# Feed-forward first product emptied by ACT with a bias column instead of by DVE with one addition

## The chip, the cores and the metric

The kernel runs on one core of a Trainium2 chip. The metric is the device time of one execution in microseconds. The kernel before took 4379.8 us, the median of 3 runs (4377.31 to 4386.19).

## What is computed

Two layers over eight batches of 1024 tokens with 256 features, all in float32. Layer 0 adds to x a causal attention with 16 heads of 16 and a mixture of 8 experts with one chosen for each token. Layer 1 adds an attention whose queries are scaled by a learned metric, and a feed-forward part. The change touches the feed-forward part alone:

```python
def _L1_ffn_ref(x, W_exp, b_exp, up_weights, up_bias, down_weights, W_con, b_con, down_bias):
    h = jnp.einsum('bsd,dh->bsh', x, W_exp) + b_exp          # 256 -> 1024
    h = butterfly(h, up_weights, D_HIDDEN)                   # linear, 10 stages
    h = jax.nn.gelu(h + up_bias, approximate=False)
    h = butterfly(h, down_weights, D_HIDDEN)                 # linear, 10 stages
    y = jnp.einsum('bsh,hd->bsd', h, W_con) + b_con
    return y + down_bias
```

Both butterflies are linear, and the kernel folds them into the two matrices and the first bias once, in its first 360 us. What is left for each token is: a product with a 256x1024 matrix, a bias, a gelu, a product with a 1024x256 matrix, and a bias.

## The kernel before, in words

**Blocks and periods.** A block is one batch in one layer (`BLOCKS`, lines 45 to 48: 16 of them, layers mostly in turn). A block's attention is done in four periods of four heads each, so there are 64 periods. In a period PE computes 12 (layer 0) or 16 (layer 1) groups of four score tiles of keys by queries (`score`, line 901, 128x512 at most), ACT takes the exponential of each (line 1106), and PE multiplies with the values (`product`, line 920). A second set of products (`max`, line 933) serves to find each query's maximum, one period ahead; DVE reduces each (line 1250).

**Work between.** All else is done in the gaps of this: normalisation, projections for queries and keys (`qk`, lines 992, 1139, 1143, 1479), values, the metric (`met1`, `met2`, lines 1029, 1037, 1161, 1168), routing and experts (line 981), the gathering of expert results (line 1713) and their addition (`combine`, line 1468), the output projection, and the feed-forward part.

**The feed-forward part.** A layer-1 block is cut into four quarters of 256 tokens. For each, four `ffn1` steps make two tiles of 128 hidden units by 256 tokens in one PSUM bank (line 1045), DVE adds the bias and writes them to `hid` in SBUF (line 1550), one gelu on ACT goes over all 128x2048 elements in place (line 1173), and `ffn2` multiplies with the second matrix (line 1055), after which DVE adds to the accumulator (line 1557). There are 8 x 4 x 4 = 128 `ffn1` steps and 32 gelus. The bias `bexp` has one column for each tile of hidden units, so a partition has one value. It is made by DVE in the fold, before the first block of layer 1 (line 1610).

**Banks.** PSUM has 8 banks: 2 for scores, 3 for maxima, 1 for the product with the values, and 2 "fill" banks that all steps between share in turn (line 56). Before PE writes a bank again it waits for the one who emptied it: `act_exp` for scores, `dve_max` for maxima, `act_fill` or `dve_fill` for fill banks (`freed`, line 650).

**Order.** The order of all work is written ahead by a planner in the program (`Desk`, line 396). It holds streams of steps with due times, one clock for each engine, and a table of costs in us: `PE_COST` (line 209) for PE and `AFTER` (line 213) for what follows on other engines. It puts the next step by due time, as the clocks and free banks allow (`begin`, `put`, `run`). All five engine programs then walk the same list, so that a cost in `AFTER` moves steps on all engines. `SIGNALS` (line 580) names the semaphores that each step raises; `Order` (line 610) counts them, and the waits are made from these counts. The engines run their own lists in order: an instruction that waits holds all behind it.

```python
    "ffn1": [("dve", 0.7)], "ffn2": [("dve", 0.7)],
```

Of the kernel before, what the change touches and what calls it, by code (L numbers as in the profile page):

```python
# [13 lines left out]
ALU = mybir.AluOpType  # L14
# [3 lines left out]
P = 128  # L18
# [13 lines left out]
QUARTER = 256  # L32
# [168 lines left out]
def width_of(kind, args):  # L201
# [13 lines left out]
    "o_turn": [("act", 0.6)], "up_turn": [("act", 0.6)], "max_turn": [("dve", 1.4)],  # L215
    "fold": [("act", 0.6)], "fold_bias": [("dve", 0.2)], "high": [("act", 1.6), ("dve", 1.9)], "high_bias": [("dve", 1.5)],
    "router": [("dve", 0.25)], "expert": [("dve", 0.45)], "met1": [("act", 0.69)], "met2": [("act", 0.69), ("dve", 0.5)],
    "ffn1": [("dve", 0.7)], "ffn2": [("dve", 0.7)],
    "ln_stats": [("dve", 0.82)], "ln_var": [("dve", 1.4)], "ln_rstd": [("pool", 1.65)], "ln_apply": [("dve", 1.0)],
    "ln_bias": [("pool", 4.5)], "hy_clip": [("dve", 0.75)], "hy_square": [("dve", 1.05)],  # L220
    "hy_a": [("dve", 0.2), ("pool", 1.65)], "hy_b": [("dve", 0.7), ("pool", 1.65)],
# [338 lines left out]
def signals(kind, args):  # L560
# [36 lines left out]
    "o_x0": [("pool_x0", 1)], "o_add": [("dve_out", 1)],  # L597
    "expert": [("pe_fill", 1), ("dve_fill", 1)],
    "met1": [("pe_fill", 1), ("act_fill", 1)], "met2": [("pe_fill", 1), ("act_fill", 1), ("dve_metric", 1)],
    "ffn1": [("pe_fill", 1), ("dve_fill", 1)], "gelu": [("act_gelu", 1)], "ffn2": [("pe_fill", 1), ("dve_fill", 1)],  # L600
    "fly": [], "fold": [("pe_fill", 1), ("act_fill", 1)], "fold_bias": [("pe_fill", 1), ("dve_fill", 1)],
    "high": [("act_high", 1), ("dve_high", 1)], "high_bias": [("dve_high", 2 * HIGH + 1)],
    "up_turn": [("pe_fill", 1), ("act_fill", 1)],
# [160 lines left out]
def pairs(v, n=2):  # L764
    return v.rearrange("p (t n) -> p t n", t=n)
# [325 lines left out]
def scalar_program(act, c, o):  # L1091
# [3 lines left out]
    for at, (kind, args, i, pieces) in enumerate(o.stages):  # L1095
# [4 lines left out]
        if kind == "score":  # L1100
            n, hq, kt, j = args
            c0, step_ = first_col(n, hq, kt), n_score // QH
            act.wait_ge(s["pe_scores"], n_score + 1)
            if j == 0 and step_ >= 2:
                act.wait_ge(s["pe_product"], step_ - 1)
            act.activation(c.prob[step_ % 2][:, j, c0:HALF], c.score[n_score % N_SCORE][:, c0:HALF], ACT.Exp,  # L1106
                           scale=SCALE).then_inc(s["act_exp"], 1)
            n_score += 1
        elif kind == "product":
            n, hq, kt = args  # L1110
            if kt < key_tiles(n, hq) - 1:
                continue
            act.wait_ge(s["pe_product"], o.after("pe_product", *("product", *args)))
            if (n, hq) != (0, 0):
                was = (n, 0) if hq == 1 else (n - 1, 1)
                act.wait_ge(s["pe_fill"], o.after("pe_fill", "heads", *was))
            act.copy(c.headsT[:], c.pv[:]).then_inc(s["act_pv"], 1)
        elif kind in ("ln_turn", "hy_turn"):
            bi, t2 = args
            dst = c.srcT[bi % 2] if kind == "hy_turn" or layer_of(bi) == 0 else c.normT  # L1120
            act.wait_ge(s["pe_fill"], o.after("pe_fill", kind, *args))
            act.copy(dst[:, :, 2 * t2 * P:(2 * t2 + 2) * P].rearrange("p c (t n) -> p t c n", t=2),
                     bank[:].rearrange("p (t c n) -> p t c n", t=2, c=2)).then_inc(s["act_fill"], 1)
        elif kind == "values" and layer_of(args[0]) == 1:
            bi, t2 = args
            act.wait_ge(s["pe_fill"], o.after("pe_fill", "values", bi, t2))
            if bi < 4 and t2 == 0:
                act.wait_ge(s["pool_const"], POOL_CONSTS)
            act.copy(c.values[bi % 2][:, 2 * t2:2 * t2 + 2, :, 0:HS],
                     bank[:].rearrange("p (t h d) -> p t h d", t=2, h=H)).then_inc(s["act_fill"], 1)  # L1130
        elif kind == "qk":
            n, half = args
            quad = n % NQ
            k0 = 64 if n % 2 == 0 else 0
            act.wait_ge(s["pe_fill"], o.after("pe_fill", "qk", n, half))
            if layer(n) == 0:
                if half == 0 and n:
                    act.wait_ge(s[f"stack_in{(n - 1) % SLOTS}"], 192 * ((n - 1) // SLOTS + 1))
                act.activation(c.part[0][:, half * HALF:(half + 1) * HALF], bank[:], ACT.Identity,
                               bias=c.b0qk[:, quad:quad + 1]).then_inc(s["act_hi"], 1)  # L1140
            else:
                act.wait_ge(s["pool_lo"], o.so_far("pool_lo", at))
                act.copy(c.rest[k0:k0 + 64, :], bank[k0:k0 + 64, :]).then_inc(s["act_fill"], 1)
        elif kind == "tile_turn":
            act.wait_ge(s["pe_fill"], o.after("pe_fill", "tile_turn", *args))
            act.copy(c.xT_tile[:].rearrange("p c n -> p (c n)"), bank[:, 0:KC * P]).then_inc(s["act_fill"], 1)
        elif kind == "route_a":
            act.wait_ge(s["dve_route"], o.after("dve_route", "route_a", *args))
            act.activation(c.logit[:], c.lwork[:], ACT.Exp).then_inc(s["act_route"], 1)
        elif kind == "hy_c":  # L1150
            act.wait_ge(s["dve_hy"], o.before("dve_hy", 4, "hy_c", *args) + 1)
            act.activation(c.small[:, 8, :], c.small[:, 6, :], ACT.Ln).then_inc(s["act_ln"], 1)
        elif kind == "o_turn":
            act.wait_ge(s["pe_fill"], o.after("pe_fill", "o_turn", *args))
            act.copy(c.turned[:], bank[:]).then_inc(s["act_fill"], 1)
        elif kind == "met1":
            bi, half, mt = args
            if (half, mt) == (0, 0):
                act.wait_ge(s["dve_bm1"], 1)
            act.wait_ge(s["pe_fill"], o.after("pe_fill", "met1", *args))  # L1160
            act.activation(c.hidden()[:, mt, :], bank[:], ACT.Tanh, bias=c.bm1[:, mt:mt + 1]).then_inc(s["act_fill"], 1)
        elif kind == "met2":
            bi, half, pair = args
            if bi > 2 and (half, pair) == (0, 0):
                was = max(b for b in range(bi) if layer_of(b) == 1)
                act.wait_ge(s["dve_fill"], o.after("dve_fill", "qk", NQ * was + NQ - 1, 1))
            act.wait_ge(s["pe_fill"], o.after("pe_fill", "met2", *args))
            act.activation(c.metric[:, pair, half * HALF:(half + 1) * HALF], bank[:], ACT.Tanh,
                           bias=c.bm2[:, pair:pair + 1]).then_inc(s["act_fill"], 1)
        elif kind == "gelu":  # L1170
            bi, q = args
            act.wait_ge(s["dve_fill"], o.after("dve_fill", "ffn1", bi, q, 3))
            act.activation(c.hid[:], c.hid[:], ACT.Gelu).then_inc(s["act_gelu"], 1)
        elif kind == "fold":
            chain, b2 = args
            act.wait_ge(s["pe_fill"], o.after("pe_fill", "fold", *args))
            rows = (c.up, c.wcon)[chain]
            act.copy(rows[:, 2 * b2:2 * b2 + 2, :], bank[:].rearrange("p (h d) -> p h d", h=2)).then_inc(s["act_fill"], 1)
        elif kind == "high":
            chain, st, g = args  # L1180
            if chain == UP:
                act.wait_ge(s["act_fill"], o.after("act_fill", "fold", UP, 3))
            else:
                act.wait_ge(s["weights_fly"], 16 * FLY_WEIGHTS)
                act.wait_ge(s["dve_bcon"], 1)
            if o.before("dve_high", 1, "high", *args):
                act.wait_ge(s["dve_high"], o.before("dve_high", 1, "high", *args))
            for k, (x, y, f) in enumerate(high_pairs(c, chain, st, g)):
                t = c.fly_t[0].rearrange("p (k d) -> p k d", k=4)
                act.activation(t[:, 2 * k, :], y, ACT.Identity, scale=f[1])  # L1190
                m = act.activation(t[:, 2 * k + 1, :], x, ACT.Identity, scale=f[2])
            m.then_inc(s["act_high"], 1)
        elif kind == "up_turn":
            hp, = args
            act.wait_ge(s["pe_fill"], o.after("pe_fill", "up_turn", hp))
            act.copy(c.wexp[:, :, 2 * hp * P:(2 * hp + 2) * P].rearrange("p c (t n) -> p t c n", t=2),
                     bank[:].rearrange("p (t c n) -> p t c n", t=2, c=2)).then_inc(s["act_fill"], 1)
# [33 lines left out]
def vector_program(dve, c, o):  # L1231
# [9 lines left out]
    for at, (kind, args, i, pieces) in enumerate(o.stages):  # L1241
# [300 lines left out]
        elif kind == "met2":  # L1542
# [1 line left out]
            g = c.metric[:, pair, half * HALF:(half + 1) * HALF]  # L1544
            dve.wait_ge(s["act_fill"], o.after("act_fill", "met2", *args))
            dve.tensor_scalar(g, g, 0.1, c.eta[:, pair:pair + 1], ALU.mult, ALU.add).then_inc(s["dve_metric"], 1)
        elif kind == "ffn1":
            bi, q, hp = args
            dve.wait_ge(s["pe_fill"], o.after("pe_fill", "ffn1", *args))
            dve.tensor_tensor(c.ffn_hidden()[:, 2 * hp:2 * hp + 2, :], pairs(bank[:]),  # L1550
                              over(c.bexp[:, 2 * hp:2 * hp + 2], (P, 2, QUARTER)), ALU.add).then_inc(s["dve_fill"], 1)
        elif kind == "ffn2":
            bi, q = args
            view = c.acc[bi % 2][:, 2 * q:2 * q + 2, :]
# [269 lines left out]
```

## Time and profile before

| | us |
|---|---|
| median of 3 runs | 4379.8 |
| lowest, highest | 4377.31, 4386.19 |
| the profiled execution | 4397.9 |
| its span, first to last instruction | 4396.2 |
| busy: PE, DVE, ACT, POOL | 4036.5, 2955.8, 2351.4, 830.8 |

The profile is of one execution. Durations, waits and the chain of waits below are of that one, which took 18.1 us more than the median. PE is TensorE, DVE is VectorE, ACT is ScalarE, POOL is GpSimd, SP is SyncE; PEld is PE's load of weights. L12 is line 12 of the kernel. A busy PE is not PE at its peak, since matmuls are pipelined. "Idle before, releaser" is the time an engine stood before an instruction and what ended it.

### The profile page before, as it was taken

What the parts mean: (1) busy time and instruction counts of PE and PEld (TensorE: products, weight loads), DVE (VectorE), ACT (ScalarE), POOL (GpSimd) and SP (SyncE); (2) the same over time, 40 slices, a digit from 0 to 9 for tenths busy, and PEclk for the clock granted to TensorE, in tenths of its full rate; (3) what the DMA queues carried; (4) which work ended last, traced back from release to release, by engine and by line L of the source; (5) the groups of instructions that cost most, each with busy time, mean ns of one, the idle gap of its engine ahead of it and who ended that gap; (6) DMA issues with size and microseconds to landing.
All of it is one profiled execution on the core that took longest, in us unless ns stands there. A gap on an engine that the chain in (4) does not pass through costs nothing.

```text
span 4396.2 us, 60337 instructions
## 1 busy us (share of the span) xinstructions
PE 4036.5 (92%) x21728; PEld 1894.8 (43%) x21728; DVE 2955.8 (67%) x6255; ACT 2351.4 (53%) x4437; POOL 830.8 (19%) x921
## 2 busy tenths in 40 slices
PE   5788999989999899998899989999889998999997
PEld 3333544335443444434444344443444344444442
DVE  5786567765776657776577656776567765776773
ACT  1345455544556445564455654556446654555665
POOL 4442211212110121202211022121211112110000
PEclk8799999999999999999999999999999999999999
DMA  6453232342213422333223332133223333211210
GB/s 178 105 136 64 74 68 42 66 91 56 30 43 71 86 37 39 57 68 77 36 39 51 69 74 38 35 56 75 69 32 49 61 76 66 28 36 15 32 23 10
DMA packets 173690, 259.63 MB, mean 59 GB/s; under 512 B 32592, under 2 KB 98384, under 8 KB 172112
## 3 DMA queue, kind: packets, MB, share of 16 engines
q1 hardware_dynamic: 167248, 238.98, 28.9%
q0 software_dynamic: 6144, 16.79, 1.5%
q8 instruction: 173, 2.83, 0.3%
q14 instruction: 125, 1.02, 0.1%
HBM read 108.60 MB, written 44.83 MB: 35 GB/s over the span
## 4 chain that ended last, share of the span: by engine, by line
PE 70%; DVE 10%; DMA 7%; issue 5%; POOL 3%; SPq 3%; ACT 2%; POOLq 0%; DVEq 0%; ACTq 0%
PE pv L920 15%; PE score L901 14%; PE max L933 12%; PE fill L1055 5%; DVE maxes L1250 5%; PE fill L992 4%; PE fill L1045 4%; PE fill L1021 2%; PE fill L1029 2%; PE fill L981 2%; PE fill L1037 2%; ACT prob L1106 2%; DMA moved<-sorted_y,place 2%; DMA x_tile<-sorted_x 1%; PE fill L1000 1%
## 5 line engine op out<-in xcount | busy, mean ns | idle before, releaser
L1106 ACT ACTIVATE prob<-score 128x512 f32<-128x512 f32 (+3 forms) x3584 | 1844.1, 552 | 1420.5 <-PE score L901 1402.9
L1250 DVE TENSOR_REDUCE maxes<-max 128x1 f32<-128x512 f32 (+3 forms) x3584 | 2049.1, 625 | 615.1 <-PE max L933 395.3
L933 PE MATMUL max<-kstack,qstack 96*128 96x512 bf16 (+3 forms) x3584 | 1140.2, 365 | 194.1 <-DVE maxes L1250 178.7
L901 PE MATMUL score<-qstack,kstack 99*128 99x512 bf16 (+3 forms) x3584 | 1195.6, 365 | 40.6 <-ACT prob L1106 30.3
L920 PE MATMUL pv<-prob,values 128*17 128x512 f32 (+3 forms) x7168 | 882.4, 565 | 33.4 <-POOL prob L1658 31.2
L901 PEld LDWEIGHTS score<-qstack,kstack 99*128 99x128 bf16 x3584 | 333.5, 98 | 807.5 <-ACT prob L1106 558.9
L933 PEld LDWEIGHTS max<-kstack,qstack 96*128 96x128 bf16 x3584 | 347.2, 99 | 704.6 <-DVE maxes L1250 441.6
L1658 POOL TENSOR_SCALAR_AFFINE_SELECT prob<-prob 128x512 f32<-128x512 f32 x256 | 166.3, 650 | 1109.0 <-ACT prob L1106 1107.9
L1055 PE MATMUL fill<-wcon,hid 128*128 128x256 f32 x1024 | 272.0, 398 | 0.0
L920 PEld LDWEIGHTS pv<-prob,values 128*17 128x17 f32 x7168 | 119.6, 96 | 340.8 <-issue 246.3
L1045 PE MATMUL fill<-normT,wexp 128*128 128x256 f32 x1024 | 257.9, 381 | 8.3 <-DVE rest L1479 8.3
L1672 POOL TENSOR_SCALAR part<-rest 128x512 bf16<-128x512 f32 x128 | 80.1, 626 | 866.7 <-DVE rest L1491 861.1
L936 PE MATMUL max<-causal,ident_bf 128*128 128x128 bf16 x1024 | 225.9, 226 | 0.0
L1055 PEld LDWEIGHTS fill<-wcon,hid 128*128 128x128 f32 x1024 | 201.8, 199 | 50.2 <-issue 10.2
L1045 PEld LDWEIGHTS fill<-normT,wexp 128*128 128x128 f32 x1024 | 188.8, 190 | 50.1 <-issue 12.6
L1668 POOL TENSOR_TENSOR rest<-rest,part 128x512 f32<-128x512 f32 x64 | 74.2, 1159 | 564.9 <-DVE part L1498 564.9
L1674 POOL TENSOR_TENSOR part<-rest,part 128x512 bf16<-128x512 f32 x128 | 148.6, 1161 | 10.7
L992 PE MATMUL fill<-srcT,w0qk 128*128 128x512 f32 x256 | 142.1, 645 | 2.5 <-DVE rest L1491 1.0
L981 PE MATMUL fill<-w_tile,xT_tile 128*128 128x256 f32 x480 | 136.2, 409 | 0.0
L992 PE MATMUL fill<-srcT,w1qk 128*128 128x512 f32 x256 | 130.6, 606 | 1.5 <-DVE hid L1550 1.4
L936 PEld LDWEIGHTS max<-causal,ident_bf 128*128 128x128 bf16 x1024 | 102.5, 100 | 60.1 <-issue 7.9
L1029 PE MATMUL fill<-normT,wm 128*128 128x512 f32 x256 | 120.0, 599 | 0.0
(185 smaller groups left out, 3337.1 us busy)
## 6 DMA issues: line engine op xcount, KB each, us to landing
qstack<-part SPq DMA_DIRECT2D x384, 128.0 KB, 6.1
kstack<-part SPq DMA_DIRECT2D x384, 128.0 KB, 6.5
w_tile<-in_expert_w SPq DMA_DIRECT2D x120, 384.0 KB, 3.1
x_tile<-sorted_x SPq DMA_DIRECT2D x120, 128.0 KB, 3.1
sorted_y<-y_tile SPq DMA_DIRECT2D x120, 128.0 KB, 1.7
acc<-in_x SPq DMA_DIRECT2D x8, 1024.0 KB, 5.5
x_scratch<-acc SPq DMA_DIRECT2D x32, 256.0 KB, 2.0
acc<-x_scratch SPq DMA_DIRECT2D x8, 1024.0 KB, 4.8
```

What stands on the lines that cost most here:

```text
L901: pe.matmul(c.score[n_score % N_SCORE][:, c0:HALF], c.kstack[slot][0:SROWS + MROWS, j, kt * P:(kt + 1) * P], c.qstack[slot][0:SROWS + MROW ...
L920: m = pe.matmul(c.pv[32 * j:32 * j + VC, c0:HALF], c.values[bi % 2][:, kt, QH * quad + j, :], c.prob[o.rank["score", (n, hq, kt, 3)] // QH ...
L933: m = pe.matmul(bank[:, 0:width], c.qstack[slot][0:SROWS, j, t * P:(t + 1) * P], c.kstack[slot][0:SROWS, j, half * HALF:half * HALF + widt ...
L936: m = pe.matmul(bank[:, width - P:width], c.ident_bf[:], c.causal[:], start=False, stop=True)
L981: m = pe.matmul(bank[:, 0:D], c.xT_tile[:, k, :], c.w_tile[:, k, :], start=(k == 0), stop=(k == KC - 1))
L992: m = pe.matmul(bank[:], c.wqk[L][:, i, quad, :], c.srcT[bi % 2][:, i, half * HALF:(half + 1) * HALF], start=(i == 0), stop=last)
L1029: m = pe.matmul(bank[:], c.wm1[:, i, mt * P:(mt + 1) * P], c.normT[:, i, half * HALF:(half + 1) * HALF], start=(i == 0), stop=last)
L1045: m = pe.matmul(bank[:, i * QUARTER:(i + 1) * QUARTER], c.wexp[:, k, (2 * hp + i) * P:(2 * hp + i + 1) * P], c.normT[:, k, q * QUARTER:(q ...
L1055: m = pe.matmul(bank[:, half * D:(half + 1) * D], c.ffn_hidden()[:, ht, half * P:(half + 1) * P], c.wcon[:, ht, :], start=(ht == 0), stop= ...
L1106: act.activation(c.prob[step_ % 2][:, j, c0:HALF], c.score[n_score % N_SCORE][:, c0:HALF], ACT.Exp, scale=SCALE).then_inc(s["act_exp"], 1)
L1250: dve.tensor_reduce(c.maxes[n % 2][:, half, j, t:t + 1], c.max[n_max % N_MAX][:, 0:width], AX, ALU.max, negate=True).then_inc(s["dve_max"], 1)
L1658: pool.affine_select(out=view, in_=view, compare_op=ALU.is_ge, fill=0.0, base=0, pattern=[[0, QH], [1, P]], channel_multiplier=-1).then_in ...
```

## The change

ACT empties the bank of `ffn1` with two activations (Identity, bias from a column of `bexp`), one for each tile of 128x256, in place of DVE's one addition over 128x512. The planner's cost and the semaphores go with it, and the gelu waits for ACT's own count. Before the first quarter's first pair ACT waits for the bias vector.

```diff
-    "ffn1": [("dve", 0.7)], "ffn2": [("dve", 0.7)],
+    "ffn1": [("act", 0.95)], "ffn2": [("dve", 0.7)],
...
-    "ffn1": [("pe_fill", 1), ("dve_fill", 1)], "gelu": [("act_gelu", 1)], "ffn2": [("pe_fill", 1), ("dve_fill", 1)],
+    "ffn1": [("pe_fill", 1), ("act_fill", 1)], "gelu": [("act_gelu", 1)], "ffn2": [("pe_fill", 1), ("dve_fill", 1)],
...
+        elif kind == "ffn1":
+            bi, q, hp = args
+            act.wait_ge(s["pe_fill"], o.after("pe_fill", "ffn1", *args))
+            if (q, hp) == (0, 0):
+                act.wait_ge(s["dve_high"], o.after("dve_high", "high_bias"))
+            for k in range(2):
+                m = act.activation(c.ffn_hidden()[:, 2 * hp + k, :], bank[:, k * QUARTER:(k + 1) * QUARTER], ACT.Identity,
+                                   bias=c.bexp[:, 2 * hp + k:2 * hp + k + 1])
+            m.then_inc(s["act_fill"], 1)
         elif kind == "gelu":
             bi, q = args
-            act.wait_ge(s["dve_fill"], o.after("dve_fill", "ffn1", bi, q, 3))
+            act.wait_ge(s["act_fill"], o.after("act_fill", "ffn1", bi, q, 3))
             act.activation(c.hid[:], c.hid[:], ACT.Gelu).then_inc(s["act_gelu"], 1)
...
-        elif kind == "ffn1":
-            bi, q, hp = args
-            dve.wait_ge(s["pe_fill"], o.after("pe_fill", "ffn1", *args))
-            dve.tensor_tensor(c.ffn_hidden()[:, 2 * hp:2 * hp + 2, :], pairs(bank[:]),
-                              over(c.bexp[:, 2 * hp:2 * hp + 2], (P, 2, QUARTER)), ALU.add).then_inc(s["dve_fill"], 1)
```

## Rows read from the trace of the kernel before

In the views by stretch the columns are: start and end of the stretch, its length, then the busy time (and instructions) of PE, PEld, DVE, ACT and POOL, the granted clock, the DMA share and GB/s.

**Rows 1.** the page of the profile: busy time of each engine, and the granted clock.

```profile
PE 4036.5 (92%) x21728; PEld 1894.8 (43%) x21728; DVE 2955.8 (67%) x6255; ACT 2351.4 (53%) x4437; POOL 830.8 (19%) x921
...
PEclk8799999999999999999999999999999999999999
```

**Rows 2.** the page's chain of work that ended last, by engine.

```profile
PE 70%; DVE 10%; DMA 7%; issue 5%; POOL 3%; SPq 3%; ACT 2%; POOLq 0%; DVEq 0%; ACTq 0%
```

**Rows 3.** line 1550 alone: min/median/max ns, then waits (us, times).

```profile
L1550 DVE TENSOR_TENSOR hid<-fill,bexp x128: 668/686/693, 543.8 to 4223.8; 128x512 f32<-128x512 f32 x128
...
  PE fill L1045: 43.1, 50
...
  PEld fill L992: 4.0, 8
```

**Rows 4.** groups of instructions, shapes apart: count, busy us, mean ns, idle before.

```profile
L1106 ACT ACTIVATE prob<-score 128x512 f32<-128x512 f32 x2816 | 1569.4, 597 | 1067.4 <-PE score L901 1053.0
...
L1106 ACT ACTIVATE prob<-score 128x256 f32<-128x256 f32 x256 | 93.3, 384 | 130.6 <-PE score L901 129.8
...
L1173 ACT ACTIVATE hid<-hid 128x2048 f32<-128x2048 f32 x32 | 61.1, 1910 | 0.7 <-DVE hid L1550 0.3
...
L1139 ACT ACTIVATE part<-fill,b0qk 128x512 bf16<-128x512 f32 x64 | 44.0, 687 | 70.4 <-PE fill L992 68.2 <-DMA kstack<-part 2.2
...
L1173 ACT ACT_TABLE_LOAD x32 | 41.1, 1283 | 0.6
...
L1190 ACT ACTIVATE hid<-wcon,high_w 128x256 f32<-128x256 f32 x12 | 6.0, 502 | 3.9 <-DVE wcon L1587 3.9
```

**Rows 5.** busy us of each engine in three attention periods with feed-forward work.

```profile
2176.40:2231.80 55.40, 53.41 (x299) 27.05 (x297) 46.24 (x81) 28.88 (x56) 11.55 (x15) 1.00 0.25 30
2231.80:2301.80 70.00, 67.43 (x366) 31.89 (x365) 50.16 (x97) 43.26 (x74) 2.94 (x3) 1.00 0.28 54
2301.80:2381.90 80.10, 79.73 (x416) 40.29 (x416) 60.68 (x132) 44.66 (x77) 21.73 (x18) 0.96 0.21 34
```

**Rows 6.** the same view of three short stretches.

```profile
2086.90:2112.40 25.50, 25.50 (x99) 15.33 (x98) 5.60 (x11) 10.87 (x20) 4.96 (x6) 1.00 0.10 28
2184.20:2188.70 4.50, 3.31 (x18) 0.90 (x11) 4.07 (x9) 4.46 (x4) 2.93 (x3) 1.00 0.00 0
2326.40:2330.90 4.50, 4.50 (x33) 4.24 (x34) 1.29 (x2) 4.46 (x4) 3.66 (x1) 0.84 0.89 130
```

**Rows 7.** timeline around one gelu: start us, duration us, engine, line, form.

```profile
2183.22 0.69 DVE L1550 TENSOR_TENSOR hid<-fill,bexp 128x512 f32<-128x512 f32 x1 [0.17 <-PE fill L1045]
...
2183.89 1.28 ACT L1173 ACT_TABLE_LOAD   x1
...
2185.46 3.68 DVE L1250 TENSOR_REDUCE maxes<-max 128x1 f32<-128x512 f32 x6 [0.39 <-PE max L933]
...
2186.80 0.39 PE L933 MATMUL max<-kstack,qstack 96*128 96x512 bf16 x1 [0.21 <-DVE maxes L1250]
```

**Rows 8.** the chain in order of time: start us, us, what; four pieces.

```profile
631.56 0.61 DVE hid L1550
...
2185.20 0.23 PE max L933
...
2185.46 3.09 DVE maxes L1250 x5
...
3764.08 0.61 DVE hid L1550
```

**Rows 9.** busy us of each engine in two repeats of eight periods.

```profile
2231.80:2766.70 534.90, 502.96 (x2709) 236.90 (x2708) 361.36 (x763) 290.82 (x547) 94.08 (x99) 0.95 0.30 55
2766.70:3296.80 530.10, 494.65 (x2709) 232.87 (x2708) 361.08 (x763) 290.60 (x547) 94.07 (x99) 0.97 0.30 55
```

**Rows 10.** timeline where the largest of these stalls of PE ends.

```profile
2140.70 0.88 DVE L1468 SCALAR_TENSOR_TENSOR acc<-moved,gates,acc 128x256 f32<-128x256 f32 x2 [9.23 <-DMA moved<-sorted_y,place]
...
2142.24 0.50 PE L933 MATMUL max<-kstack,qstack 96*128 96x384 bf16 x1 [6.68 <-DVE maxes L1250]
```

## The prediction

> **What bounds the kernel now.** I read the busy table first: PE is busy 92% of the span, DVE 67%, ACT 53%, and the granted clock stands at nine tenths or more in all slices but the first two [rows 1]. The chain that ended last says the same in another way: 70% of it is PE, 10% DVE and only 2% ACT [rows 2]. The reader is to see that the change touches neither the matmuls nor their number. It moves work between two engines that both have room, so it can only pay or cost through moments in which PE waits for one of them.
>
> Then the line itself. The addition at line 1550 runs 128 times at 0.686 us (median), and in 50 cases DVE had been idle before it, 43.1 us in all, waiting for PE. Almost nobody waits for it: the largest entry is 4.0 us in 8 waits [rows 3]. In attention periods that hold feed-forward work DVE is busy 46.24 of 55.40, 50.16 of 70.00 and 60.68 of 80.10 us, ACT 28.88, 43.26 and 44.66, while PE is busy 53.41, 67.43 and 79.73 [rows 5]. So ACT has more room than DVE in each, but PE fills the periods.
>
> Last, the places where PE does stop. Around a gelu ACT is shut to the scores for a table load of 1.283, the gelu of 1.910 and a table load back, some 4.5 us [rows 4]; in the stretch from 2184.2 ACT is busy 4.46 of 4.50 us and PE only 3.31 [rows 6]. The timeline shows what PE does there: with both score banks full it multiplies for the maxima, and DVE takes six of them in 3.68 us, 0.61 each; PE waits 0.21 us before one of these products [rows 7]. In the chain of waits the same spot reads "DVE maxes x5, 3.09 us", where one max product of PE is worth 0.23 when DVE does not set the pace [rows 8]. That is where a gain or a loss of this change must arise.
>
> **What it removes.** 128 additions of 0.684 us are 87.5 us of DVE time, almost all beside PE's work. What of it lies on the path I take from the chain in order of time: it passes through line 1550 eleven times, 0.60 or 0.61 us each, the first at 631.56 and the last at 3764.08 [rows 8]. 11 x 0.61 = **6.7 us**, behind a run of maxima each time. Bounds: nothing, if the max run next to it simply waits for PE instead; and 18.9 us if in addition each of the 32 gelu stretches starts with DVE ahead by one maximum and PE thus turns one DVE-paced max (0.61) into one at its own pace (0.23): 6.7 + 32 x 0.38 = 18.9. I take 6.7, since the chain shows these and no others. The head-of-line wait for PE (43.1 us) goes from DVE's queue, where maxima stood behind it, to ACT's, where exponentials stand behind it and PE waits for their score banks.
>
> **What it adds.** Two activations of 128x256 from PSUM with a bias column, 256 in all. No such row exists. The exponential of that shape without a bias column takes 0.384; the bias column costs what the 512-wide Identity takes above the 512-wide exponential, 0.687 - 0.597 = 0.090; so 0.474 each, 0.948 a pair [rows 4]. Bounds: 2 x 0.384 = 0.77 below, and 2 x 0.502 = 1.00 above, from the Identity with a scale column of line 1190 [rows 4]. ACT gets 128 x 0.948 = 121 us and goes from 2351 to about 2473 us, 56% of the span; DVE falls to about 2868. Neither becomes the bound. The 64 Identities of line 1139 have no table load in their group [rows 4], so I add none.
>
> The Trainium skill (ScalarE: Activation LUTs, What ACT_TABLE_LOAD costs) puts an activation with a column bias at 280 ns + 0.833 ns per element and lets neighbours overlap by 93 ns; as an estimate that makes a pair 0.89 us, and the sum below would be 0.5 us lower by it.
>
> Of the 32 groups of four pairs, the last pair stands directly ahead of a gelu. The shut time of ACT grows there from 4.5 us by up to 0.948. In the stretch read, PE is idle (4.50 - 3.31) / 4.50 = 26% [rows 6]; at that rate each costs 0.948 x 0.26 = 0.25 us, 32 of them **8.0 us**. Bounds: nothing, because in the stretch from 2326.4 PE is busy 4.50 of 4.50 with a gelu running [rows 6]; and 0.948 x (0.61 - 0.23) / 0.61 = 0.59 us each, 18.9 in all, if every added moment goes by DVE's pace of maxima.
>
> The other 96 pairs stand in stretches like that of the metric products, which ACT already empties in the same way (activations of 128x512 with a bias column among them) and where PE is busy 25.50 of 25.50 us [rows 6]. I cost them at **nothing**: two score banks, three max banks and the next fill pieces cover them. If that cover is gone, each costs at most the longer hold of the fill bank, 0.948 - 0.684 = 0.26 us, 25 us for 96.
>
> **Waits and queues.** The gelu's wait for DVE becomes a wait for ACT itself; it was worth 0.3 us in all [rows 4]. One wait is added, for the bias vector before the first pair of quarter 0; that vector is long made. No DMA moves, and SP and POOL issue the same instructions. PE's waits for a free fill bank now look at ACT's count where a feed-forward product was the last user.
>
> **The order.** The table of costs changes from DVE 0.7 to ACT 0.95, and the planner lays out all five engines' programs by it, so many instructions change places from the first feed-forward part on. What this is worth can't be read from any row; a scale for it is that two repeats of the same eight periods take 534.90 and 530.10 us [rows 9], 4.8 apart. I take 0 and keep 5 us to each side of a case for it.
>
> **The sum.** The profiled execution took 4397.9 us in all, 4396.2 of it the span. 4397.9 - 6.7 + 8.0 = 4399.2. It stands 18.1 us above the median of the three timed runs, 4379.8; taken off, the forecast is **4381 us**. A measurement of this kernel can tell about 0.2%, 8.8 us, from no change, so this is "same".
>
> **Rivals.**
> - **DVE's relief pays in full (0.27).** The 18.9 us of the upper bound come in and ACT's longer shut time is covered. For it: DVE is at 83% in the period from 2176.4 [rows 5] and in the chain with 10% against ACT's 2% [rows 2]. Against: few wait for line 1550 [rows 3]. 4379.8 - 18.9 = 4361.
> - **The gelu shut time decides (0.25), slower.** Place: the last pair of each of 32 groups; price: 0.59 us each, 18.9 us, with no relief of DVE, 4379.8 + 18.9 = 4399; with the whole 0.948 lost it would be 4410. It decides as soon as a gelu costs more than (6.7 + 8.8) / 32 = 0.48 us. For it: PE is already idle there and the chain goes by DVE's maxima. Against: the stretch where PE stays full. The Trainium skill (ScalarE: Activation LUTs, Rules for kernel authors) says that additions belong on VectorE rather than ScalarE. In engine time the rows side with it, 0.684 against 0.948, but they give no more of a stall than the price above.
> - **The new order moves a large stall (0.08 each way).** At 2140.70 a gather is late: DVE stands 9.23 us at line 1468, the maxima behind it wait, and PE stands 6.68 us [rows 10]. Five of the repeats have such a stall. If the new order clears them, 5 x 6.68 = 33 us go, 4346; if it makes as many more, 4413. For it: only the order decides where this falls. Against: the gather and stack due times are not edited.
>
> **How the numbers follow.** The forecast has 0.32, the rivals 0.27, 0.25, 0.08 and 0.08. Faster by over 0.2%: 0.27 + 0.08 = 0.35; within: 0.32; slower: 0.25 + 0.08 = 0.33. The likeliest case by itself spans 4372 to 4388. As cases of both signs hold most of the chance, the range reaches over them: from 4361 less 5, 4356, to 4409, close to the whole loss at the gelus; outside it are mainly the two cases of the large stall.
>
> **What would show it.** Right: ACT's groups of the new line read some 0.47 us each x256, ACT is busy about 2473 and DVE about 2868 us, PE's busy time stands within 10 us, and the gelu stretches last 0.2 to 0.3 us longer, with one more max product in some. The eleven chain pieces of line 1550 are gone and nothing of the new line has taken their place. Wrong: line 1250's waits for PE shrink by 20 us or more together with the span (relief), or PE's waits before maxima grow near each gelu by 0.5 us (shut time), or the stalls at line 1468 differ in number (order). A pair well above 1.00 us, or table loads at the new line, would make the price itself wrong.

## The result: slower by 37 us

| | before | after |
|---|---|---|
| median of 4 runs each, us | 4383.0 (4377.3 to 4386.7) | 4420.2 (4418.9 to 4425.4) |
| ratio to before, 95% interval | | 1.0088, 1.0071 to 1.0106 |
| profiled execution, us | 4397.9 (span 4396.2) | 4419.2 (span 4417.3) |

The forecast was 4381 us with a range from 4356 to 4409, so the result lies outside it. The median of before has one run more than the 4379.8 us above. The profiled execution of before is 15 us above its median and that of after is not, so the two traces differ by 21 us, not 37.

From the page of after, busy time and the chain by engine; they answer to [rows 1, 2]:

```profile
PE 4028.7 (91%) x21728; PEld 1887.0 (43%) x21728; DVE 2869.9 (65%) x6127; ACT 2443.3 (55%) x4693; POOL 830.8 (19%) x921
...
PE 71%; DVE 9%; DMA 7%; issue 5%; ACT 3%; POOL 2%; SPq 2%; POOLq 0%; DVEq 0%; ACTq 0%
...
L1176 ACT ACTIVATE hid<-fill,bexp 128x256 f32<-128x256 f32 x256 | 107.3, 470 | 86.3 <-PE fill L1045 86.3
```

What the change does directly is there: DVE lost 86 us as forecast, ACT gained 92 where 121 were forecast, PE did the same matmuls. These busy times do not show where 37 us went. The new line alone, in the view of one line (as [rows 3]):

```profile
L1176 ACT ACTIVATE hid<-fill,bexp x256: 465/472/476, 539.7 to 4242.2; 128x256 f32<-128x256 f32 x128
...
  PE fill L1045: 86.3, 126
...
  PEld fill L1045: 2.6, 3
```

Hardly any engine waits for it; 2.6 us is the largest entry. Around the gelu of [rows 7] the timeline reads:

```profile
2183.80 0.84 ACT L1176 ACTIVATE hid<-fill,bexp 128x256 f32<-128x256 f32 x2 [0.27 <-PE fill L1045]
...
2184.53 0.49 ACT L1106 ACTIVATE prob<-score 128x384 f32<-128x384 f32 x1
...
2185.04 1.28 ACT L1182 ACT_TABLE_LOAD   x1
...
2186.74 3.68 DVE L1259 TENSOR_REDUCE maxes<-max 128x1 f32<-128x512 f32 x6
...
2187.48 0.39 PE L933 MATMUL max<-kstack,qstack 96*128 96x512 bf16 x1 [0.36 <-DVE maxes L1259]
```

The pair takes 0.84 us, an exponential lies between it and the table load, and DVE takes six maxima as before. But the chain of waits, which went through DVE's maxima here [rows 8], now goes through ACT:

```profile
2184.18 0.47 ACT hid L1176
...
2186.33 1.91 ACT hid L1182
...
2188.26 1.28 ACT L1106
```

It touches line 1176 in nine places, 5.1 us in all, and takes in a whole gelu in seven; the chain of before took in one. That alone is no price: in the trace of experiment 1 below, whose time did not change, line 1176 has 6.1 us of the chain. The busy time by period shows where to look for the loss; this is the view of [rows 5], for the same periods and the one that follows them:

```profile
2176.90:2230.20 53.30, 51.62 (x290) 25.43 (x289) 43.05 (x74) 32.62 (x66) 10.26 (x15) 1.00 0.25 31
2230.20:2300.50 70.30, 69.74 (x380) 34.80 (x378) 45.30 (x78) 45.12 (x80) 5.96 (x7) 1.00 0.28 51
2300.50:2387.10 86.60, 78.79 (x410) 37.42 (x409) 62.90 (x143) 47.38 (x84) 19.63 (x16) 0.98 0.21 34
2387.10:2450.40 63.30, 57.59 (x303) 19.83 (x301) 44.38 (x81) 38.08 (x71) 4.51 (x5) 0.95 0.31 63
```

The last period of before, in the same view:

```profile
2381.90:2441.30 59.40, 57.06 (x301) 19.30 (x300) 45.08 (x83) 38.56 (x72) 5.33 (x6) 0.97 0.37 70
```

The first is 2.1 us shorter than before, the second the same; the third is longer by 6.5 us (80.10 before) and the fourth by 3.9. In the third PE stands idle 7.8 us against 0.4. The third period's instruction counts differ (410 for 416 on PE, 143 for 132 on DVE): steps have changed places. The fourth period is longer in all five repeats (by 3.3 to 6.0 us, from one first score product to the next), the third in four of them (by 5.3 to 7.8), and the first sixteen periods together are 9 us shorter than before (1160.8 us from the start for 1170.0).

**First stall: a load late in its queue.** The chain of waits of after, in order of time:

```profile
2295.51 0.59 SPq L828
...
2296.15 5.76 DMA acc<-in_x
...
2301.94 2.71 DVE stats L1291 x8
2304.65 1.20 DVE maxes L1259 x2
...
2305.89 1.21 PE max L933 x2
```

The timeline of the same spot:

```profile
2301.94 2.71 DVE L1291 BATCH_NORM_STATS2 stats<-acc 128x6 f32<-128x256 f32 x8 [7.10 <-DMA acc<-in_x]
...
2305.29 0.40 PE L933 MATMUL max<-kstack,qstack 96*128 96x512 bf16 x1 [4.44 <-DVE maxes L1259]
```

The chain of before at its place:

```profile
2288.79 5.56 DMA acc<-in_x
...
2294.37 0.07 DVE stats L1282
```

The reader is to see one DMA of nearly the same length (5.56 and 5.76 us), issued 7.4 us later, each time counted from the start of its own trace. In the new order the load of the next block stands behind three stores of turned maxima (line 828) on SP's queue, and those wait for the last steps of a chain on DVE. In the order of before it stood ahead of them. DVE's statistics (`ln_stats`) wait for the load, the maxima stand behind the statistics in DVE's program, and PE stands behind the maxima.

**Second stall: the first expert tile.** Issues on POOL and SP in the timeline of after, and PE's first product of the tile:

```profile
2377.15 1.09 POOL L1702 DMA_INDIRECT sorted_x<-tok,place  x1 [2.28 <-DVE tile_ex L1464]
...
2390.25 0.60 SPq L823 DMA_DIRECT2D kstack<-part  x1
2391.26 0.97 POOL L1702 DMA_INDIRECT sorted_x<-tok,place  x1 [5.34 <-issue]
...
2403.91 0.66 PE L975 MATMUL fill<-ident,x_tile 128*128 128x128 f32 x2 [5.04 <-DMA x_tile<-sorted_x]
```

Of before:

```profile
2368.50 1.09 POOL L1698 DMA_INDIRECT sorted_x<-tok,place  x1 [5.19 <-DVE tile_ex L1455]
...
2379.39 0.97 POOL L1698 DMA_INDIRECT sorted_x<-tok,place  x1 [2.13 <-issue]
...
2386.34 0.41 PE L975 MATMUL fill<-ident,x_tile 128*128 128x128 f32 x2 [1.64 <-DMA x_tile<-sorted_x]
```

Eight indirect scatters took 11.9 us from first to last and now take 15.1. The new order lets SP send the twelve copies of the query and key stacks (lines 822 and 823) in the middle of them, from 2383.19 to 2390.85, and the last scatter is issued only behind these, at 2391.26. It then takes 8.40 us to land, against 2.41 before, while the copies are under way; experiment 7 holds them back. The tile that PE reads next stands behind the copies in SP's program, yet SP is done with their issue by 2390.85: the tile waits for the last scatter. The first scatter is late as well, 76.7 us into its period against 66.7. The chain of waits of after at this place:

```profile
2391.26 8.40 DMA sorted_x<-tok,place
...
2400.88 2.90 DMA x_tile<-sorted_x
```

and of before:

```profile
2379.39 2.41 DMA sorted_x<-tok,place
```

Before, the tile was issued 3.6 us after the last scatter's issue (at 2383.03), now 9.6 us after it.

Over the whole execution, in the view of waits (us, times, longest), before:

```profile
PE max L933 <- DVE maxes L1250: 178.7, 257, 8.6
...
POOL sorted_x L1698 <- issue: 41.0, 56, 6.5
...
DVE stats L1282 <- DMA acc<-in_x: 21.7, 6, 5.6
...
PE fill L975 <- DMA x_tile<-sorted_x: 15.7, 11, 3.5
```

and after:

```profile
PE max L933 <- DVE maxes L1259: 189.3, 255, 8.6
...
POOL sorted_x L1702 <- issue: 52.5, 56, 6.5
...
PE fill L975 <- DMA x_tile<-sorted_x: 36.9, 10, 5.3
...
DVE stats L1291 <- DMA acc<-in_x: 30.5, 6, 7.1
```

PE waits 10.6 us more for maxima and 21.2 more for tiles. The theory is that both stalls come from the order, not from the engine that does the addition; the rival is that ACT's shut time at the gelus, which the chain now passes through, costs what was feared. Experiments 1 and 2 separate them.

### The profile page after: what moved, and what is told of

It reads as the page before. It is cut to its first block, busy times and chain, and to the rows that moved or that the text cites. A ratio compares the mean times of both kernels' runs of the same rounds, so it can differ in the third digit from the quotient of the medians.

```text
span 4417.3 us, 60465 instructions
## 1 busy us (share of the span) xinstructions
PE 4028.7 (91%) x21728; PEld 1887.0 (43%) x21728; DVE 2869.9 (65%) x6127; ACT 2443.3 (55%) x4693; POOL 830.8 (19%) x921
## 4 chain that ended last, share of the span: by engine, by line
PE 71%; DVE 9%; DMA 7%; issue 5%; ACT 3%; POOL 2%; SPq 2%; POOLq 0%; DVEq 0%; ACTq 0%
PE pv L920 16%; PE score L901 14%; PE max L933 12%; PE fill L992 5%; PE fill L1055 5%; PE fill L1045 4%; DVE maxes L1259 4%; PE fill L1021 2%; PE fill L1029 2%; PE fill L981 2%; PE fill L1037 2%; ACT prob L1106 2%; DMA moved<-sorted_y,place 1%; POOL sorted_x L1702 1%; PE fill L1000 1%
## 5 line engine op out<-in xcount | busy, mean ns | idle before, releaser
L933 PE MATMUL max<-kstack,qstack 96*128 96x512 bf16 (+3 forms) x3584 | 1135.1, 366 | 205.8 <-DVE maxes L1259 189.3
L1176 ACT ACTIVATE hid<-fill,bexp 128x256 f32<-128x256 f32 x256 | 107.3, 470 | 86.3 <-PE fill L1045 86.3
```

Of the source, the lines that this page charges most:

```text
L933: m = pe.matmul(bank[:, 0:width], c.qstack[slot][0:SROWS, j, t * P:(t + 1) * P], c.kstack[slot][0:SROWS, j, half * HALF:half * HALF + widt ...
```

## The experiments

All ratios are to the kernel before, on the same chip as the experiment. The chips' medians for it were 4391.9 us (experiments 1 to 4), 4391.5 (5 to 8), 4395.8 (9 to 11) and 4397.4 (12).

**1. The move of the emptying alone.** The planner gets its old cost back, so the order is that of before; ACT still does the work.

```diff
-    "ffn1": [("act", 0.95)], "ffn2": [("dve", 0.7)],
+    "ffn1": [("dve", 0.7)], "ffn2": [("dve", 0.7)],
```

> The change with the planner's old cost for ffn1 (DVE 0.7), so that all five engines keep the order of before and only the emptying moves to ACT. Theory 'order': the 37 us come from the new order, so this run stands within 0.2% of before (ratio 0.998 to 1.002, 4374 to 4392 us), or a little under it. Rival 'shut time': the longer ACT work ahead of each gelu costs, so this run keeps most of the loss (ratio 1.006 to 1.009, above 4409 us), with more PE waits before maxima at each of the 32 gelus.

Measured: 4393.7 us, ratio 1.000 (0.9988 to 1.0012). The engine's change costs nothing that this measurement, good to some 5 us, can tell.

**2. The new order alone.** The kernel before with only the line of costs changed, to `("act", 0.95)`: DVE does the addition.

> The kernel before with only the planner's cost changed to ACT 0.95: the order of the changed kernel, the addition still on DVE. Theory 'order': the loss is here in full, ratio 1.007 to 1.011, with DVE waiting some 7 us at line 1282 for a load in five periods. Rival 'shut time': ratio 0.998 to 1.002.

Measured: 4442.6 us, ratio 1.0128 (1.0106 to 1.0151). The whole loss and more is the order's. In this order the activations are worth 0.4% (1.0088 against 1.0128; the difference is good to some 0.3%). The granted clock differs too, 0.956 against 0.9605 in the medians of the runs, and what part of the 0.4% goes through it is not shown.

**3. The load put first.** After, with the load moved ahead of the turned maxima in the list, which changes places on SP alone.

```diff
+def load_first(out):
+    for at in [k for k, x in enumerate(out) if x[0] == "load"]:
+        back = [k for k in range(max(0, at - 12), at) if out[k][0] == "max_turn"]
+        if back:
+            out.insert(back[-1], out.pop(at))
+    return out
...
-        self.stages = stages()
+        self.stages = load_first(stages())
```

> The changed kernel with one edit of the list: a block load that the planner put within twelve steps behind the turning of the maxima goes ahead of it again, which touches the SP queue alone. Theory 'order, by the load': DVE's wait for the loaded block falls from 7 us to about 3 in five periods, PE's wait behind it from 4.4 to 0 or 1, and the run gains 15 to 25 us on the changed kernel: ratio to before 1.003 to 1.006. If the load is not what the order costs: ratio 1.008 to 1.010. Rival 'shut time': also 1.008 to 1.010.

Measured: 4413.7 us, ratio 1.0050 (1.0031 to 1.0069), with DVE's waits for `in_x` at 19.9 us, fewer than before the change. Of the loss of 0.0088, 0.0038 is the load's place, good to some 0.0026.

**4. The statistics late as well.** In the same list, a block's four statistics steps are put directly ahead of the step that reads them, so that fewer of DVE's maxima queue behind the load.

```diff
+    for at in [k for k, x in enumerate(out) if x[0] == "ln_var" and x[1][0] > 1]:
+        moved = [x for x in out[:at] if x[0] == "ln_stats" and x[1][0] == out[at][1][0]]
+        out[:at] = [x for x in out[:at] if x not in moved] + moved
```

> As the one before, and the statistics of a block, which wait for its load, stand directly ahead of the variance step on DVE, behind some ten more steps, so that maxima are reduced first. Theory 'order, by the load': no wait of DVE for a load above 2 us is left and the ratio to before is 1.000 to 1.004, since the transposes of expert tiles that follow from this chain come earlier too or stay. If only the expert tiles' late arrival costs: ratio 1.005 or more with PE's 5 to 6 us waits for x_tile still there. Rival 'shut time': 1.008 or more.

Measured: 4393.0 us, ratio 1.0004 (0.9993 to 1.0014).

```profile
PE max L944 <- DVE maxes L1270: 154.5, 243, 7.3
...
PE fill L986 <- DMA x_tile<-sorted_x: 38.4, 13, 5.2
...
DVE stats L1302 <- DMA acc<-in_x: 3.5, 4, 1.2
```

This view of the waits of experiment 4 (its lines stand eleven further down) shows the first stall gone (`in_x` 30.5 to 3.5, PE behind maxima 189.3 to 154.5) and the second untouched. DVE's waits for the blocks of layer 1 (`x_scratch`) fell too, from 51.9 to 35.0 us, but are not gone.

The period that held the first stall did not come back to its old length:

```profile
2282.60:2367.10 84.50, 81.46 (x410) 38.71 (x409) 60.80 (x137) 47.79 (x84) 19.56 (x16) 0.94 0.21 34
```

It was 80.10 us before and 86.60 in after. PE's idle time in it fell from 7.8 to 3.0 us, yet its busy time for the same 410 products rose from 78.79 to 81.46 us, with the granted clock at 0.94 in place of 0.98: TensorE stood at half clock (0.50, 1.2 of 2.4 GHz) for two stretches, 2307.7 to 2311.1 and 2338.6 to 2345.3, where after had one of 3.4 us, beginning at 2305.5 as the stall ended. So of the 4.8 us of idle time won here, the clock took 2.7 back. The rest of what experiment 4 won lies elsewhere, as in the second period of each layer-0 block (66.4 to 64.1 us in the first repeat).

**5 and 6. The same for the old order.** Experiment 5 is the kernel before with the statistics late; experiment 6 is experiment 1 with the same three lines.

> The kernel before with one edit of the list: a block's statistics stand directly ahead of its variance step on DVE. Theory: DVE's waits for loads (73 us in 13 waits before) hold maxima also in the old order, so this takes 8 to 20 us off: ratio 0.995 to 0.998. If e4 only healed what the new order had broken: ratio 0.999 to 1.001.

> The same edit of the list with the old order and the emptying on ACT. By the run with the old order the engine itself is worth nothing, so this stands within 0.2% of the run with DVE and the same edit. If DVE's relief pays once the load waits are gone: 0.2 to 0.4% faster than it.

Measured: 4369.7 us, 0.9950 (0.9936 to 0.9963), and 4366.7 us, 0.9934 (0.9920 to 0.9948). So the statistics' place cost the old order at least as much as the new one, 0.5 to 0.7% against 0.46%: it is a fault of both, and only the load's part of experiments 3 and 4 is the change's doing. The intervals of the two overlap, so the engine again makes no difference that was measured.

**7. The first tile put first.** Experiment 4, with the issue of the first expert tile moved ahead of the stack copies where those stood between it and the scatter.

```diff
+    for at in [k for k, x in enumerate(out) if x[0] == "tile_in" and x[1][0] > 1 and x[1][1] == 0]:
+        back = [k for k in range(max(0, at - 60), at) if out[k][0] == "stack"]
+        behind = max(k for k in range(at) if out[k][0] == "scatter")
+        if back and back[0] > behind:
+            out.insert(back[0], out.pop(at))
```

> The changed kernel with load and statistics mended as in e4, and a block's first expert tile fetched ahead of the stack copies that the new order put in front of it on SP. Theory 'late expert rows': the last scatter waits 5.3 us because twelve stack copies go out behind the first scatters; with them held back its wait falls to about 2 us, PE's wait for x_tile from 38 us to under 20, and the run gains 10 to 25 us on e4: ratio to before 0.995 to 0.999. If the delay of the stack copies costs as much: within 0.1% of e4 (1.000).

Measured: 4380.1 us, 0.9973 (0.9961 to 0.9985), 0.0031 below experiment 4. PE waits 18.8 us for tiles in place of 38.4, and POOL 40.5 in place of 54.3 between its scatters, as in the order of before; the last scatter of the block shown above now waits 2.03 us and lands after 2.40, so the stack copies were what held it. The edit does two things at once: it issues the tile earlier and it keeps the stack copies out of the scatters. In return PE's waits for exponentials rose from 33.9 to 45.1.

**8. Another cost.** After, with 0.85 in place of 0.95, near the measured 0.84.

> The changed kernel with the planner's cost for the pair at 0.85, what a pair takes by the trace, in place of 0.95. Its list still puts the load of a layer-0 block behind the turning of the maxima, but the routing again early and the first expert tile ahead of the stack copies. Theory of two late transfers: it loses by the first and not by the second, ratio 1.003 to 1.006, with a DVE wait near 7 us for the load in four or five periods and PE's wait for x_tile near 15 us. If the order were mere noise without these two places: anywhere from 0.998 to 1.010.

Measured: 4394.9 us, 1.0008 (0.9998 to 1.0018), below what I expected. The late load is there (39.2 us of waits for `in_x`, more than after's 30.5), but the tiles are in time (13.8 us). A tenth of a microsecond in one entry of the planner's table is worth 0.8% of this kernel. My expectation took the late load for the whole price of an order.

**9. That order mended.** The edits of experiment 4 on the list of experiment 8.

> The kernel after with the list built at an activation cost of 0.85 instead of 0.95, and in it the load put ahead of the turned maxima and the statistics directly ahead of their use. If the two stalls that the load causes (its landing, and statistics that stand ahead of the maxima on DVE) hang on no one list, this gains over the unmended list of the same cost what the old list gained, 22 to 27 us: ratio to the kernel before 0.994 to 0.996, waits of DVE for in_x under 5 us. If the list is luck through and through, moving entries by hand in it is as likely to lose: ratio 0.999 to 1.005. If it comes out below 0.993, the list of 0.85 is better than the old one apart from its load.

Measured: 4348.0 us, 0.9899 (0.9882 to 0.9915): the fastest of all, 1% below the kernel before, and below the 0.993 that I had set as the sign that this list is better than the old one apart from its load. The gain over experiment 8 is 0.0109, above the 0.005 to 0.007 that the old order got. The third and fourth of the periods above, in this kernel:

```profile
2265.70:2344.60 78.90, 78.51 (x410) 38.82 (x409) 59.49 (x138) 47.10 (x83) 18.79 (x15) 0.96 0.21 34
2344.60:2402.40 57.80, 55.49 (x301) 18.96 (x300) 45.02 (x83) 38.57 (x72) 5.34 (x6) 1.00 0.38 72
```

They were 86.60 and 63.30 in after, and PE is again busy for all but 0.4 us of the first, at a granted clock of 0.96.

**10 and 11. The price of ACT's time.** Experiment 1, with a pair cut into eight activations of 64 columns: the last of each four pairs, the one ahead of the gelu (experiment 10), or the other three (experiment 11).

```diff
+            cut = QUARTER // 4 if hp == 3 else QUARTER
             for k in range(2):
-                m = act.activation(c.ffn_hidden()[:, 2 * hp + k, :], bank[:, k * QUARTER:(k + 1) * QUARTER], ACT.Identity,
-                                   bias=c.bexp[:, 2 * hp + k:2 * hp + k + 1])
+                for at in range(0, QUARTER, cut):
+                    m = act.activation(c.ffn_hidden()[:, 2 * hp + k, at:at + cut],
+                                       bank[:, k * QUARTER + at:k * QUARTER + at + cut], ACT.Identity,
+                                       bias=c.bexp[:, 2 * hp + k:2 * hp + k + 1])
```

> The old list with the emptying on ACT; of each expert half tile's four pairs of sums the last is emptied by eight activations of 64 columns in place of two of 256, so the gelu behind it begins later by an amount that this trace will show. The nearest row is an activation of 128x64 at 0.252 us: eight make 2.0 us against 0.84, so 1.2 us more, 32 times, 38 us in which the row of scores is shut longer. If a quarter of such time reaches the end, as my sum took it: 10 us over the unsplit kernel, ratio 1.0023 with 1.001 to 1.004. If the shut time is paid in full (a rival of the prediction, at its hardest): 38 us, ratio 1.0085. If TensorE finds other work for all of it: ratio 1.000.

> The same, but the first three pairs of each half tile are split in eight and the last is left as two: 96 pairs with 1.2 us more each, 115 us of added ACT work, none of it directly ahead of a gelu. My sum put such work at nothing: ratio 1.000 with 0.999 to 1.001. If ACT's time counts wherever it lies, in the proportion that an emptied bank delays the next product (the pairs come one after another through a few banks), a quarter of it, 29 us: ratio 1.0065.

Measured: 4416.4 us, 1.0050 (1.0035 to 1.0064), and 4425.4 us, 1.0065 (1.0051 to 1.0079). The group of the pieces in the trace of experiment 10:

```profile
L1178 ACT ACTIVATE hid<-fill,bexp 128x64 f32<-128x64 f32 x256 | 56.0, 330 | 22.5 <-PE fill L1045 22.5
```

A set of eight holds ACT for 56.0 / 32 = 1.75 us, 0.91 more than a pair: 29 us were added in experiment 10 and 87 in experiment 11, not the 38 and 115 expected. Against experiment 1 the times rose by 0.0050 and 0.0065, 22 and 29 us, each good to some 8 us. So time added directly ahead of a gelu costs some 75% of itself (between half and all), about three times the 26% that I had read from one stretch, and time added at the other pairs costs some 33% (24 to 42), where I had put nothing. PE's waits for exponentials (line 901 for line 1106), experiment 1, then 10:

```profile
PE score L901 <- ACT prob L1106: 32.4, 71, 2.2
```

```profile
PE score L901 <- ACT prob L1106: 48.5, 97, 2.2
```

In experiment 11 the same entry reads 56.2 us. The chain of waits holds far more of the line than this, 41.7 us in experiment 10 and 79.1 in experiment 11, so its share again overstates the price. These are prices of time added to a pair; what the first 0.84 us of a pair costs was not measured apart from DVE's relief.

**12. The best list with DVE.** Experiment 9, emptied by DVE's addition.

> The list of the last kernel with that cost (0.85, load first, statistics late), with the first product emptied by DVE's addition instead of the two activations. The move of the emptying by itself was worth nothing in the old list (ratio 1.000) and 0.4% in the list of 0.95 (1.0128 against 1.0088). If what made the difference there was DVE standing behind its load stalls, which the activations do not queue behind, it is gone here: ratio within 0.0015 of 0.9899. If ACT is the better engine in every list with more work packed into it, this is 0.3 to 0.5% slower: 0.993 to 0.995. If the shut time at the gelus, now priced at some 0.7 to 0.8 us each, decides in a denser list, DVE is the better one: 0.985 to 0.988.

Measured: 4354.0 us, 0.9904 (0.9878 to 0.9930), against 0.9899 for ACT. This is the first of the three expectations: the 0.4% of experiment 2 is not there in this list. That it went because DVE no longer stands behind the load is argued, not shown, since the list differs from that of experiment 2 in its cost as well, and the difference is good to some 0.3% only.

## Why the prediction was wrong

**The step that failed is "The order": "I take 0 and keep 5 us to each side".** The order was worth 37 us or more: experiment 2, with nothing but the new order, lost 1.28%. I had named the edit of the cost table, said that it moves steps on all five engines, and then scaled its worth by two repeats of one and the same order [rows 9]. Their difference of 4.8 us shows how evenly one order runs, not how far two orders lie apart. Eight lists were timed here, and the planner's own three, on the same ACT code, gave 1.0000, 1.0008 and 1.0088.

**The rival of the order had the kind right and the place wrong.** It named the late gather. The gather's stall stands in after as it did before [rows 10]:

```profile
2142.10 0.88 DVE L1477 SCALAR_TENSOR_TENSOR acc<-moved,gates,acc 128x256 f32<-128x256 f32 x2 [9.45 <-DMA moved<-sorted_y,place]
...
2143.64 0.10 PEld L933 LDWEIGHTS max<-kstack,qstack 96*128 96x128 bf16 x1 [7.37 <-DVE maxes L1259]
```

What moved were two others of the same make: an engine's program in fixed order, with an instruction in it that waits for a DMA, and PE's supply behind that. I gave it 0.08 at 4413.

**The two terms.** "-6.7 + 8.0" made +1.3 us, and experiment 1 measured none, within about 5 us. The balance was right, and by what experiments 10 and 11 show that was partly luck: the price at the gelus came too low by their slopes, and the other 96 pairs "at nothing" are not free by them. If the slopes hold for a pair's own 0.84 us as well, it costs some 20 us at the 32 gelus and 27 at the 96 others (an estimate), and as the balance is even, DVE's relief must give back about as much, far above the 6.7 us of the eleven chain pieces. That is worked out, not shown: no run took DVE's load away with nothing put on ACT.

**The price of the pair.** I took 0.948 us, within 0.77 and 1.00; the trace has 0.84, since two neighbours of 0.472 overlap by 0.10 us. I had added two durations of single instructions. That makes 14 of the 30 us by which ACT's 2443 stay below the forecast of 2473; the line itself takes 107.3 us, and the rest of ACT's work came out 15 us shorter than before, which I had not forecast. The Trainium skill (ScalarE: Activation LUTs, What ACT_TABLE_LOAD costs) lets neighbours overlap by some 93 ns, which is in the estimate of 0.89 us. The measured overlap of 0.10 us agrees, and the measured pair is nearer to that estimate than to my sum. The Trainium skill (ScalarE: Activation LUTs, Rules for kernel authors) puts additions on VectorE. No run here was faster for it: in the old list and in the best one both engines gave the same time (experiments 1 and 12), and in the list of 0.95 the addition on VectorE was the slower by 0.4%.

**What was forecast and came.** DVE's 2868 us (2869.9), PE's busy time within 10 us (7.8 less), the chain pieces of line 1550 gone, and no table loads of the new line's own. What I had named as a sign beside these did not come: the new line did take a place in the chain, nine of them, with the gelus behind it. Nor did the stretch shown gain a max product; there are six in both.

**What stays open.** The load's place accounts for 0.0038 of the 0.0088 and the tile's for 0.0031, and each difference is good to some 0.002 to 0.003; the 0.0019 left is not placed. Set against the old order with the same ACT code and the same late statistics, more is left: experiment 7 stands at 0.9973 and experiment 6 at 0.9934, 0.0039 apart (good to 0.0018), 17 us. So between a fifth and nearly half of the loss is the order's without a named place. Nor is it shown why the list of 0.85 is better than the old one once mended. The clock goes with it: for the same products PE was busy 4006.9 us in the profiled execution of experiment 9, 4033.4 in that of experiment 8 and 4036.5 in that of before, and the median granted clock of the runs was 0.962 in experiment 9 and 0.958 in experiment 8. Whether that is cause or effect of the shorter time is not shown. The list of 0.85 has period 31 at 51.8 us against 55.4, measured between the first score products of two periods, but which exchange of steps does that was not tried.

## What to carry to other kernels

Where a cost table feeds a planner, an edit of a cost is a change of schedule: time it by itself, with the old code, before the new code is judged. Then read the list around each DMA whose landing an in-order engine waits for, and ask for every one of them which instructions came to stand ahead of its issue, and which stand behind its wait. Put the consumer of a DMA as late in its engine's program as its own reader allows: three lines of that were worth 0.5 to 0.7% here under the old order, while in one and the same order the engine that adds the bias was worth nothing. Do not take a line's share of the chain of waits for its price: in experiment 11 it was 79.1 us of the chain, and the time rose by 29.

## What the runs showed of the hardware that I had not expected

- Two neighbouring activations of 128x256 with a bias column, from PSUM, take 0.84 us, 0.10 less than twice their 0.472. Of eight with 64 columns each reads 0.330 us and adds 0.219 to the busy time, so cutting one in four parts doubles the cost of ACT.
- Between the issues of two indirect scatters POOL stood 0.30 us; where SP's stack copies had gone out among them it stood 5.34 us before the last, against 2.13 before the change, and that scatter took 8.40 us to land against 2.41. With the copies held back behind the tile these waits fell from 54.3 to 40.5 us in all.
- Idle time taken away from TensorE was not won in full: in the period of experiment 4, 4.8 us less of it came with 2.7 us more of busy time for the same products, at a granted clock of 0.94 for 0.98.
